# Two attention layers on one core: score shifts worked out among the token projections, and pairs of exponential tiles added by a DMA

**Profile.** The page is one execution under the profiler, slowest core; times in us unless marked ns, Lnnn a source line. Parts: engine busy times, 40 slices in busy tenths (PEclk is TensorE's granted clock), DMA queues, the critical chain, the costliest instruction groups (busy, mean ns, idle before and its releaser), DMA issues. The chain is left out here.

```text
span 2302.9 us, 51395 instructions
## 1 busy us (share of the span) xinstructions
PE 2076.9 (90%) x22252; PEld 892.5 (39%) x22252; DVE 1609.9 (70%) x1928; ACT 1415.6 (61%) x1691; POOL 225.4 (10%) x238
## 2 busy tenths in 40 slices
PE   6996999399999999999769898999669999999986
PEld 3443444134443444443334444444324334434332
DVE  4555544399999999999745333331359999999967
ACT  3222322199999999999632212121169999999935
POOL 2332222000000000000012120201000000000003
PEclk9998999699999999999979999999879999999998
DMA  5556432434044044031043101000152222243031
GB/s 164 201 193 205 146 110 92 123 76 96 14 107 107 12 98 107 27 83 48 30 137 109 55 19 55 19 19 19 56 122 62 69 58 49 48 123 70 11 119 73
DMA packets 158078, 191.89 MB, mean 83 GB/s; under 512 B 17577, under 2 KB 120241, under 8 KB 156818
## 3 DMA queue, kind: packets, MB, share of 16 engines
q1 hardware_dynamic: 157842, 188.50, 29.0%
HBM read 116.89 MB, written 71.50 MB: 82 GB/s over the span
## 5 line engine op out<-in xcount | busy, mean ns | idle before, releaser
L1015 ACT ACTIVATE att_pt<-att_sc 128x1024 f32<-128x1024 f32 (+1 forms) x1216 | 1097.8, 1043 | 30.5 <-PE att_sc L922 20.4
L1042 DVE TENSOR_TENSOR att_acc<-att_acc,att_pt 128x1024 f32<-128x1024 f32 (+3 forms) x816 | 893.7, 1155 | 16.2 <-ACT att_pt L1015 16.2
L918 PE MATMUL att_sc<-keys_ctx_q,keys_ctx_k 97*32 97x512 f16 x8192 | 548.3, 382 | 53.4 <-DMA keys_ctx_q<-M 47.7
L936 PE MATMUL att_po<-att_pt,keys_ctx_v 128*32 128x512 f32 x4096 | 529.1, 592 | 0.0
L918 PEld LDWEIGHTS att_sc<-keys_ctx_q,keys_ctx_k 97*32 97x32 f16 x8192 | 211.6, 96 | 499.6 <-issue 268.2
L936 PEld LDWEIGHTS att_po<-att_pt,keys_ctx_v 128*32 128x32 f32 x4096 | 123.5, 110 | 100.5 <-issue 0.6
L1042 DVE TENSOR_TENSOR att_acc<-att_pt 128x1024 f32<-128x1024 f32 (+1 forms) x96 | 108.9, 1175 | 74.5 <-ACT att_pt L1015 74.5
L947 PE MATMUL att_pden<-att_pt,const_ones 128*32 128x256 f32 x1600 | 125.1, 388 | 0.0
L1503 DVE TENSOR_TENSOR ffn_htl<-ffn_h,ffn_hth 128x512 f16<-128x512 f32 x64 | 48.5, 765 | 100.6 <-POOL ffn_hth L1434 100.6
L1508 DVE SCALAR_TENSOR_TENSOR ffn_tmp<-ffn_main,ffn_b 128x512 f32<-128x512 f32 x16 | 11.1, 691 | 130.1 <-PE ffn_main L163 130.1
L1370 ACT ACTIVATE ffn_h<-ffn_main,ffn_b 128x512 f32<-128x512 f32 x64 | 43.7, 687 | 91.9 <-PE ffn_main L163 84.1
(11 more groups left out here) (238 smaller groups left out, 2663.1 us busy)
## 6 DMA issues: line engine op xcount, KB each, us to landing
VC<-ctx_v SPq DMA_DIRECT2D x16, 1024.0 KB, 4.2
keys_ctx_v<-VC SPq DMA_DIRECT2D x16, 1024.0 KB, 8.1
keys_ctx_k<-KH SPq DMA_DIRECT2D x32, 384.0 KB, 9.6
KH<-ctx_kh SPq DMA_DIRECT2D x16, 512.0 KB, 3.0
KL<-ctx_kl SPq DMA_DIRECT2D x16, 512.0 KB, 4.1
keys_ctx_q<-QH SPq DMA_DIRECT2D x64, 128.0 KB, 9.7
ffn_w<-in_L_ffn_W_dram SPq DMA_DIRECT2D x8, 1024.0 KB, 5.8
keys_ctx_k<-KL SPq DMA_DIRECT2D x16, 384.0 KB, 9.3
```

The costliest lines, as they stand in the source:

```text
L918: mm = pe.matmul(sc[keys, 2 * (u % SLOTS) + h, cut:CH], seg.k[:, kt // TT, head, kt % TT * P + band * D:kt % TT * P + (band + 1) * D], seg ...
L936: mm = pe.matmul(po[part, cut:CH], seg.v[:, kt, part], exps(i)[:, h, cut:CH], start=first, stop=last, skip_group_check=True)
L1015: act.activation(exps(i)[:, 2 * pair:2 * pair + 2, cut:CH], sc[:, 2 * (u % SLOTS):2 * (u % SLOTS) + 2, cut:CH], ACT.Exp, scale=EXP_SCALE). ...
L1042: dve.tensor_tensor(a[:, heads, cut:CH], other[:, heads, cut:CH], p[:, heads, cut:CH], ALU.add).then_inc(add_done, 1)
```

**Old kernel.**

| | before |
|---|---|
| time, median of 3 | 2303.7 us |
| profiled execution, its own time | 2304.66 us |
| its span | 2302.9 us |
| TensorE busy | 2076.9 us (90%) |
| VectorE busy | 1609.9 us (70%) |
| ScalarE busy | 1415.6 us (61%) |
| GpSimd busy | 225.4 us (10%) |
| mean granted TensorE clock | 0.959 |
| DMA | 191.89 MB, mean 83 GB/s |

**Task.**

```python
def _L0_xattn_ref(x, cross_input, ...):       # 2 batches, T = 1024, 16 heads of D = 32, C = 512
    q = _heads(x @ Wq + bq); k = _heads(x @ Wk + bk); v = _heads(x @ Wv + bv)
    att = jnp.einsum('bhqd,bhkd->bhqk', q, k) * scale
    att = jnp.where(causal[None, None], att, -jnp.inf)
    y = jnp.einsum('bhqk,bhkd->bhqd', jax.nn.softmax(att, axis=-1), v)
    qc = _heads(x @ Wcq + bcq)
    kc = _heads(cross_input @ Wck + bck)      # 2048 context keys
    vc = _heads(cross_input @ Wcv + bcv)
    attc = jnp.einsum('bhqd,bhkd->bhqk', qc, kc) * scale
    y = y + jnp.einsum('bhqk,bhkd->bhqd', jax.nn.softmax(attc, axis=-1), vc)
    return y.transpose(0, 2, 1, 3).reshape(x.shape[0], T, C) @ Wp + bp
...
x = x + _L0_xattn_ref(_layernorm(x, axis=-1), ctx_512, ...)
x = x + _L0_ffn_ref(_layernorm(x, axis=-1), ...)            # GELU 512 -> 2048 -> 512, gated
x = x + _L1_xattn_ref(_layernorm(x, axis=-1), ctx_512, ctx_512, ...)   # attention to 2048 context keys
x = x + _L1_ffn_ref(_layernorm(x, axis=-1), L1_ffn_rhs)     # int8-rounded 512 x 512 product
```

**Patch.**

- The stage `sh0` goes. Its work is spread over the token projections: the norms' matmuls stand between the value products, VectorE multiplies the query norms with the largest key norm so far, ScalarE takes the root, and VectorE scales it to the shift rows, chunk by chunk. The operands and shift rows of the first three units are loaded in the token stage, after the second of its four chunks. The key and query buffers now have 128 partitions.
- In context chunks that are followed by a context chunk, steps 2 and 3, 7 and 8 (and 12 and 13 in `att1`) are pairs: a DMA issued by GpSimd adds the first tile onto the second (SBUF to SBUF, 4 heads x 512 x 128 in fp32, 1 MB), and VectorE adds the sum to its accumulator 7 steps after the second tile's step. In these chunks TensorE sums one tile (step 11) in place of three; in the other context chunks three (10, 11, 13). VectorE has then 11 adds a chunk in `att1` and 12 in `att0`, where it had 12.
- The ring has 7 tiles in `att0` and 5 in `att1`, beside 2 for each pair. One tile of `att1` lies in the buffer `q2`.
- The high fp16 part is made by VectorE, no longer by ScalarE, and the lags of the closing steps of a chunk are new. The denominators are summed 6 steps later where the next chunk is a context chunk.
- Units of `att0` come in the order of `att1` (all groups of a batch first), and the first loads of the quantised product go into a context unit's buffers during the last unit.

```diff
-PE_SUMS = (5, 9, 13)
+PE_SUMS, PE_SUMS_LAST = (11,), (10, 11, 13)
+PAIR_LATER = 7
 HALVES = [slice(0, CH // 2), slice(CH // 2, CH)]
 HALF_LATER = 2
 PE_SUMS_CAUSAL = (3,)
 
 
-LAG_COPIED, LAG_TURNED, LAG_INVERTED, LAG_SPREAD = (1, 1), (1, 3), (2, 4), (3, 5)
-LAG_SCALED, LAG_WHOLE, LAG_HIGH, LAG_LOW = (4, 6), (5, 7), (10, 11), (11, 12)
-LAG_LOADED, LAG_LOADED_AHEAD, LAG_STORED = 2, 20, 13
+LAG_COPIED, LAG_SUMMED, LAG_TURNED, LAG_INVERTED, LAG_SPREAD = (1, 1), (0, 6), (1, 9), (2, 10), (3, 11)
+LAG_SCALED, LAG_WHOLE, LAG_HIGH, LAG_LOW = (4, 12), (5, 13), (6, 14), (7, 15)
+LAG_LOADED, LAG_LOADED_AHEAD, LAG_STORED = 2, 20, 15
...
+        prod, root_b = w32[:, 0, 0:2, :], w32[:, 1, 0:2, :]
+        rows = s.sb("rows", [P, 2, CH], F16)
+        kmax, kmax_so_far = s.sb("kmax", [P, NX], F32), s.sb("kmax_so_far", [P, B], F32)
+        kmax_ctx = s.sb("kmax_ctx", [P, B], F32)
+        top, top_all, over = s.sb("top", [P, 2, NX], F32), s.sb("top_all", [P, 2], F32), s.sb("over", [P, 2], F32)
+        key_row = s.sb("key_row", [1, 1, CH], F16)
...
+                def store_rows(i):
+                    sp.wait_ge(rows_done, i + 1)
+                    for n in range(2):
+                        for g in range(HG):
+                            sp.dma_start(scr["M"][n][g, i // QC, :, i % QC * CH:(i % QC + 1) * CH], rows[g * D:g * D + HPG, n, :]).then_inc(rows_stored, 16)
+
+                def load_unit(seg, n):
+                    sp.wait_ge(stored, START + NST * QC)
+                    sp.wait_ge(rows_stored, 16 * 2 * HG * QC)
+                    seg.load_operands(sp, scr, n)
+                    seg.load_shifts(sp, n)
...
                 for i in range(0, NX - 1):
-                    wait_alone(sp, s.sp_passed, s.xn_ready, START + (i + 1) * TT)
+                    sp.wait_ge(s.xn_ready, START + (i + 1) * TT)
                     load(i + 1)
                     stores(i)
+                    store_rows(i)
+                    if i == QC - 1:
+                        for seg, n in first_units:
+                            load_unit(seg, n)
                 stores(NX - 1)
+                store_rows(NX - 1)
                 sp.wait_ge(stored, START + NST * NX)
+                sp.wait_ge(rows_stored, 16 * 2 * HG * NX)
+                for seg, _ in first_units:
+                    sp.wait_ge(seg.row_set, 16)
...
+                def norms(i, k):
+
+                    z = NORM_ORDER[k]
+                    pe.wait_ge(sq_done, START + i * 3 * CT + CT * (z + 1))
+                    if 3 * i + k >= 2:
+                        pe.wait_ge(norm_read, 3 * i + k - 1)
+                    for j in range(CT):
+                        mm = pe.matmul(norm[j * D:(j + 1) * D, (3 * i + k) % 2, :], const["headsum"][:], sq[:, z, j, :], start=True, stop=True)
+                    mm.then_inc(norm_done, 1)
...
-                    for z in range(3):
-                        pe.wait_ge(sq_done, START + i * 3 * CT + CT * (z + 1))
-                        if z == 2:
-                            pe.wait_ge(norm_read, 3 * i + 1)
-                        for j in range(CT):
-                            mm = pe.matmul(norm[j * D:(j + 1) * D, z % 2, :], const["headsum"][:], sq[:, z, j, :], start=True, stop=True)
-                        mm.then_inc(norm_done, 1)
+                        if (kind, j) == ("v", 0):
+                            norms(i, 0)
+                        if (kind, j) == ("v", 1):
+                            norms(i, 1)
+                            norms(i, 2)
+                pe.wait_ge(top_done, 2)
+                pe.wait_ge(norm_read, 3 * NX)
+                pe.matmul(norm[0:1, 1, 0:2], const["ones"][:, 0:1], over[:], start=True, stop=True).then_inc(votes_done, 1)
...
+                def root_of_bounds(i):
+                    act.wait_ge(norm_read, 3 * i + 3)
+                    if i:
+                        act.wait_ge(rows_done, i)
+                    act.activation(root_b, prod, ACT.Sqrt).then_inc(root_done, 1)
...
+                def own_keys(i):
+
+                    dve.wait_ge(norm_done, START + 3 * i + 1)
+                    dve.tensor_reduce(kmax[:, i:i + 1], norm[:, 3 * i % 2, :], AX.X, ALU.max).then_inc(norm_read, 1)
+                    dve.wait_ge(norm_read, 3 * i + 1)
+                    dve.tensor_reduce(kmax_so_far[:, i // QC:i // QC + 1], kmax[:, i // QC * QC:i + 1], AX.X, ALU.max).then_inc(own_max_done, 1)
+
+                def bounds(i, n):
+
+                    of_keys = kmax_ctx if n else kmax_so_far
+                    dve.wait_ge(norm_done, START + 3 * i + n + 2)
+                    dve.wait_ge(own_max_done, 2 * i + 1)
+                    if i:
+                        dve.wait_ge(root_done, i)
+                    dve.tensor_scalar(prod[:, n, :], norm[:, (3 * i + n + 1) % 2, :], of_keys[:, i // QC:i // QC + 1], None, ALU.mult).then_inc(norm_read, 1)
+
+                def shifts(i):
+
+                    dve.wait_ge(root_done, i + 1)
+                    if i:
+                        dve.wait_ge(rows_stored, 16 * 2 * HG * i)
+                    dve.tensor_scalar(rows[:], root_b, -1.0 / SHIFT, -SHIFT_MAX, ALU.mult, ALU.max).then_inc(rows_done, 1)
...
+                dve.wait_ge(own_max_done, 2 * NX)
+                dve.tensor_reduce(top_all[:], top[:], AX.X, ALU.max).then_inc(top_done, 1)
+                dve.wait_ge(top_done, 1)
+                dve.tensor_scalar(over[:], top_all[:], (BOUND_MAX / EXP_SCALE) ** 2, None, ALU.is_gt).then_inc(top_done, 1)
+                shifts(NX - 1)
+                dve.wait_ge(votes_done, 1)
+                dve.tensor_copy(const["exact"][:, 0:2], norm[0:1, 1, 0:2]).then_inc(flags_done, 1)
...
+                    ahead = qc + 1 < QC or w + 1 < len(units) and not units[w + 1][0].causal
+                    joined = pairs if ahead and not seg.causal else ()
+                    direct_sums = PE_SUMS_CAUSAL if seg.causal else PE_SUMS if ahead else PE_SUMS_LAST
+                    adder = "pe" if m in direct_sums and len(kts) > 4 and cut == 0 else "dve"
+                    adder = "moved" if m in [a for a, _ in joined] else "late" if m in [b for _, b in joined] else adder
...
+        late_at = {t + PAIR_LATER: t for t in range(S) if steps[t][5] == "late"}
+        turn = {}
+        for t in range(S + PAIR_LATER):
+            if t < S and steps[t][5] == "dve":
+                turn[t] = len(turn) + 1
+            if t in late_at:
+                turn[late_at[t]] = len(turn) + 1
+        slot, before, holder, in_ring, pair_of, pair_use, pair_uses = [], [], {}, 0, {}, {}, [0] * len(pairs)
+        for t in range(S):
+            if steps[t][5] == "moved":
+                pair_of[t] = pair_of[t + 1] = sum(pair_uses) % len(pairs)
+                pair_uses[pair_of[t]] += 1
+                pair_use[t] = pair_use[t + 1] = pair_uses[pair_of[t]]
+            if steps[t][5] in ("moved", "late"):
+                k = depth + 2 * pair_of[t] + (steps[t][5] == "late")
+            else:
+                k, in_ring = in_ring % depth, in_ring + 1
+            slot.append(k)
+            before.append(holder.get(k))
+            holder[k] = t
...
+        own = depth + 2 * len(pairs) - len(spare)
+        pt = s.sb("pt", [P, own, HPG, CH], F32)
...
+                def load_first(w):
+                    wait_alone(sp, s.sp_passed, pv_done, ends[w])
+                    for k, sem in enumerate(stored):
+                        sp.wait_ge(sem, 32 * len(range(k, stores(w - 1), len(stored))))
+                    product.load_first(sp, io, scr)
...
-                def high_part(c):
-                    if not unit(c).final:
-                        return
-                    k = outs(c) - 1
-                    if with_self:
-                        act.wait_ge(y_full, k + 1)
-                    else:
-                        act.wait_ge(fin_done, c + 1)
-                    v = k // QC
-                    if k % QC == 0 and v >= len(stored):
-                        act.wait_ge(stored[v % len(stored)], 32 * (v // len(stored)))
-                    act.activation(yh[:, k % slots, :], t_out[:, k % slots, :], ACT.Copy).then_inc(yh_done, 1)
-
-                at, rest = schedule([(copy_output, lag(*LAG_COPIED)), (high_part, lag(*LAG_HIGH))])
+                at, rest = schedule([(copy_output, lag(*LAG_COPIED))])
...
-                        before = i - depth
-                        act.wait_ge(pv_done, before + 1 + (HALF_LATER if steps[before][5] == "pe" else 0))
-                        if steps[before][5] != "pe":
-                            act.wait_ge(add_done, 2 * consumed(before))
+                    if pair == 0 and before[i] is not None:
+                        old = before[i]
+                        act.wait_ge(pv_done, old + 1 + (HALF_LATER if steps[old][5] == "pe" else 0))
+                        if steps[old][5] == "moved":
+                            act.wait_ge(paired[pair_of[old]], 16 * pair_use[old])
```

(71 more changed lines are left out.)

61 lines of the change are left out of this document (38 added, 23 removed).

**Predicted.** The prediction took three engines as nearly full in the attentions, with ScalarE having the least to give. Its sum was 2303.7 - 10 (second attention) - 7 (first) - 15 (shift rows) = 2271.7 us, predicted as 2272 us, range 2248 to 2304 us.

**Effect.** The kernel now needs 3.0% more time.

The changed kernel takes 2370.99 us (median of 4 runs, 2365.6 to 2376.91), against 2303.39 us before: a ratio of 1.0296, 95% interval 1.0275 to 1.0317. It is 67.6 us slower where 32 us less were forecast. The profiled execution has a span of 2370.6 us, against 2302.9.

What follows compares the result with a forecast made beforehand.

Steps and rivals of the forecast that it cites:

- 7 us off the stage: First attention: 7 us gained from the high fp16 part leaving ScalarE; its causal chunks are not limited by ScalarE alone.
- ScalarE sets the time of a chunk of the second attention: Second attention: ScalarE has least to give, with 31.1 us of work in a chunk of some 31.2 us.
- TensorE's lost sums as no gain: Context chunks: up to 2.5 us of TensorE's summing matmuls go per chunk, no gain by itself.
- the 30.4 us that the prediction had as ScalarE's own: Second attention: ScalarE's work that stays in each chunk after the high fp16 part (0.64 us) leaves.
- The forecast of 10 us there: Second attention: 0.64 us of high fp16 part off the path in each of 16 chunks, 10 us gained.
- 15 us net: Shift-row stage: of 39.4 us between last norm copy and VectorE's first add, 15 us gained after some loss.
- The strongest way to the other side: Attentions: late 1 MB adds, VectorE waiting some 2 us in 23 chunks; with a token-stage stall 2320 us; slower: chance 0.12.

**Why the prediction was wrong.**

**The main cause of the loss was not in the sum: an ordering wait between TensorE and VectorE.** The change delays VectorE's reading of a chunk's denominators from step 3 to step 9 of the next chunk and, in context chunks before a causal one, moves the first tile that TensorE sums directly from step 5 to step 10. Both use the same tile in PSUM, so that sum has to wait for the reading. VectorE has nine adds (2.28 us each) ahead of the reading, and TensorE comes to step 10 some 7 us too early. That is 53.6 us of waits of TensorE's matmuls in eight units, and the first attention grows by 67.3 us. Moving the reading three steps forward in the first attention brought back 60.7 us (2310.28 against 2370.99 us); moving the sums to steps 13 to 15 brought back 47 us (2323.65 us, one run). The prediction had no term for this wait and took 7 us off the stage. It compared engine totals, in which VectorE's adds stay at twelve, and never set the new positions of one engine against those of another. Both positions were in the diff.

**That ScalarE sets the time of a chunk of the second attention was wrong.** The prediction read it from its 97.91 us of 100, and so counted TensorE's lost sums as no gain and the high fp16 part that leaves ScalarE (0.64 us a chunk) as the gain. In a kernel without pairs, but with the high part on VectorE, the chunk stayed at 31.33 us: nothing came of it. With the pairs it fell to 30.46 us. TensorE had been the limit at 99.94 us of 100, and ScalarE became it afterwards, at 29.9 us of exponentials and 0.6 us of copy, close to the 30.4 us that the prediction had as ScalarE's own. The high part costs VectorE 0.42 us where the prediction gave it 0.7. The forecast of 10 us there has the right sign by luck: 15 chunks gave 13 us by another engine's relief, and the last one, with its direct sum at step 10, lost 7.0 (36.2 against 29.2 us from the copy before it), which leaves the measured 6.2 us. With the sums at steps 13 to 15 the last chunk took 30.7 us, so 5.5 of the 7.0 are that ordering wait and what follows from it.

**The pairs do not pay in the first attention.** With the wait for the reading removed, by moving it three steps forward, they cost 9.7 us against the kernel without them (685.0 against 675.3 us). VectorE has as many adds as without them in a unit's two context chunks, 24, and the first chunk is 1.2 us shorter; at the end of the unit TensorE waits for VectorE's last add, 12.6 us in eight waits. Which part of it does this, the late adds, the shorter ring or the later closing steps, no run separates.

**The move of the shift rows was right in mechanism, and its loss was mis-sized.** The prediction took 15 us net, "after some loss" from 6 MB of operands that meet the token loads. With the fourth token chunk's load issued ahead of the operands the first exponential came at 435.65 us, 21.2 us earlier than before the change. As written it came at 461.73 us: 26.1 us of loss, behind a single wait of 30.39 us of VectorE for that load. The operands issued ahead of it were 8704 KB by the sizes of their issues, more than the 6 MB. The loss was larger than the gain, and the start came 4.9 us later than before the change.

**The strongest way to the other side came true in part, and was not the loss.** It held that DMA adds would land after the 7 steps (13.7 us) they are given, with a stall in the token stage beside it. The stall came. The adds land 6.9 to 15.5 us after issue in the second attention (median 8.5), so some are late: VectorE waits for them 20.8 us in ten waits there and 1.2 us in the first attention, but ScalarE's pace does not change by it. The traffic that they put on the DMA engines did not slow the other engines: with a DMA share of 0.73 and 0.83 in two stretches of 100 us, in place of 0.24 to 0.44, an exponential takes 0.933 us instead of 0.931 and an add 1.215 us instead of 1.213. The Trainium skill's page "SBUF — State Buffer", section "Who interferes with whom", says that a DMA never contends with a compute engine. Here the trace agrees, by those same two pairs of durations.

What each part of the change was worth by itself, in the runs: the move of the shift rows -21 us once the loads are ordered, the order of those loads +26 us, the high part on VectorE 0 us in the second attention and, with the new order of units, -3 us in the first (675.2 against 678.5 us), the pairs in the second attention -6 us, the pairs in the first +10 us, the late reading against the early sum +61 us. These add up to +67 us, as measured. The kernel with the parts that gain, the loads in order and no pairs in the first attention takes 2270.57 us, 0.9868 of before (0.984 to 0.9896). That lies close to the 2272 us that were forecast for the change as written, but for other reasons.

**What to carry to other kernels.**

When a change moves one engine's step later in its program, list every instruction of the other engines that waits for it, with the step it stands at, and count the busy time that lies ahead of both; totals per engine don't show such a wait. Where three engines are over 96% busy, find the one that sets the pace before relieving another: here it was the one with 99.94 us of 100, and 0.64 us a chunk off the one with 97.91 gave nothing. Loads issued early for a later stage must stand behind the loads that the present stage still needs.

**What the runs showed that was not expected.**

- The stops of TensorE cost more than they last. With the reading three steps earlier 53.6 us of them went, 12.6 us of smaller waits came, and the first attention was 60.8 us shorter (685.0 against 745.8 us). One reason is the clock: 1.00 in this stage before the change, it was at 0.50 to 0.55 for the 2 us after each stop. After two stops of the same length (7.26 and 7.21 us) the chunk took 41.4 us where the clock was back at 1.00 after 4 us, and 42.5 us where it was still at 0.58. How much of the rest is the clock is not worked out.
- A DMA that adds 1 MB in SBUF onto 1 MB in SBUF lands in 8.5 us (median of 45 in the second attention), and its issue keeps GpSimd busy for 0.86 us. The Trainium skill's page "DMA: Bandwidth & Descriptors", section "SWDGE vs HWDGE vs iDMA", says that accumulating DMAs must be issued from GpSimd. Here all are, and no run tried another issuer.
- Taking 0.64 us of copies a chunk off ScalarE, busy 98% of the time, changed the chunk by 0.01 us at most.
